# A gated cross-attention block: the weights' transfers are issued after the first context block has landed

### Which function is being tuned?

```python
def xattn(x, ctx):                      # both quantised to fp8 steps, in blocks
    xq = quant_dequant_act_1x128(x)     # one scale for each row and 128 columns
    wq = quant_dequant_weight_128x128(ctx)   # one scale for each 128x128 block
    return jnp.einsum('emk,enk->emn', xq, wq)

def h_bitlinear(x, w):                  # w is made ternary by its mean magnitude
    xq = act_quant(fwht(x))             # Hadamard transform, 8-bit codes
    wq = weight_quant(w)
    return jnp.einsum('bsh,oh->bso', xq, wq)

def ffn(h, w_gate, w_up, w_down):
    return h_bitlinear(silu(h_bitlinear(h, w_gate)) * h_bitlinear(h, w_up), w_down)

x = x + tanh(g_xattn) * xattn(layernorm(x), ctx)
x = x + tanh(g_ffn) * ffn(layernorm(x), w_gate, w_up, w_down)
```

### What does the change do?

The sync engine waits on the semaphore of the first context block (16 is the full count of one transfer) after it has issued x, the context and the Hadamard matrix, and ahead of its first weight transfer. Nothing else is changed.

```diff
             for k in range(KB):
                 sp.dma_start(tiles(ctx_sb[:, :], KB)[:, k, :], inputs[T + k]).then_inc(ctx_loaded[k], 16)
             sp.dma_start(had[:, :], hadamard).then_inc(had_loaded, 16)
+            sp.wait_ge(ctx_loaded[0], 16)
             for m, w in enumerate((w_gate, w_up, w_down)):
                 for k in range(QUARTERS):
                     sp.dma_start(quarter(raw, m, k), w[k]).then_inc(w_loaded[m][k], 16)
```

### What did one profiled run look like?

The page is one execution under the profiler, slowest core; times in us unless marked ns, Lnnn a source line. Parts: engine busy times, 40 slices in busy tenths (PEclk is TensorE's granted clock), DMA queues, the critical chain, the costliest instruction groups (busy, mean ns, idle before and its releaser), DMA issues.

```text
span 85.3 us, 1205 instructions; the slowest of 8 cores (84.6 to 85.3 us)
## 1 busy us (share of the span) xinstructions
PE 61.5 (72%) x334; PEld 40.7 (48%) x334; DVE 68.8 (81%) x156; ACT 70.2 (82%) x115; POOL 47.0 (55%) x70
## 2 busy tenths in 40 slices
PE   0000245199979978979899998999758996988920
PEld 0000124197524455855334795754627885437810
DVE  1044999997996887899999999999999989789240
ACT  1688479999993999989996899997999999869400
POOL 4002059999996999999704006609999636000000
PEclk9999999999999999999999999999999999999999
DMA  0959999999999999999997000000000000000321
GB/s 3 311 183 296 309 292 307 353 346 365 334 326 311 323 369 334 365 338 330 330 307 277 8 0 0 0 0 0 8 0 0 0 0 0 0 4 0 123 67 63
DMA packets 3465, 14.89 MB, mean 175 GB/s; under 512 B 386, under 2 KB 1154, under 8 KB 1922
## 3 DMA queue, kind: packets, MB, share of 16 engines
q1 hardware_dynamic: 3312, 14.75, 52.5%
q10 hardware_dynamic: 146, 0.07, 0.3%
HBM read 14.29 MB, written 0.52 MB: 174 GB/s over the span
## 4 chain that ended last, share of the span: by engine, by line
PE 25%; DVE 20%; POOL 16%; ACT 14%; issue 14%; DMA 5%; SPq 1%; DVEq 0%; POOLq 0%
PE bank L1258 8%; PE bank L1202 6%; DMA ctx_sb<-own_dram 5%; POOL ctx_sb L368 5%; ACT ternary L463 4%; ACT ternary L468 4%; POOL ternary L352 4%; POOL ctx_sb L360 4%; DVE cols L982 3%; ACT raw L580 2%; DVE lo L860 2%; POOL had_w L376 2%; PE bank L1160 2%; PE bank L1124 2%; PE bank L1161 2%
## 5 line engine op out<-in xcount | busy, mean ns | idle before, releaser
L463 ACT ACTIVATE ternary<-raw 128x2048 bf16<-128x2048 f32 (+1 forms) x11 | 18.4, 1673 | 0.0
L1202 PE MATMUL bank<-ternary,xqT 128*128 128x512 bf16 x64 | 15.5, 379 | 0.4 <-DVE ternary L794 0.4
L387 POOL TENSOR_SCALAR ternary<-ternary 128x2048 bf16<-128x2048 int16 (+1 forms) x6 | 10.7, 1790 | 6.2 <-DVE ternary L789 3.8
L468 ACT ACTIVATE ternary<-raw,cols 128x2048 int16<-128x2048 f32 (+1 forms) x7 | 11.5, 1636 | 1.8 <-DVE cols L781 1.8
L382 POOL TENSOR_SCALAR ternary<-raw,cols 128x2048 int16<-128x2048 f32 (+1 forms) x6 | 10.5, 1756 | 0.7 <-DVE cols L781 0.7
L1160 PE MATMUL bank<-had_w,hi 128*128 128x256 f32 (+1 forms) x32 | 9.6, 328 | 1.7 <-DVE lo L860 1.7
L1202 PEld LDWEIGHTS bank<-ternary,xqT 128*128 128x128 bf16 x64 | 5.9, 100 | 6.9 <-issue 1.0
L1161 PE MATMUL bank<-had_w,lo 128*128 128x256 f32 (+1 forms) x32 | 9.0, 309 | 0.0
L1153 PE MATMUL bank<-ctx_sb,stage 128*128 128x512 f32 x16 | 8.0, 621 | 0.7 <-POOL ctx_sb L368 0.7
L1105 PE MATMUL bank<-ident,cam 128*128 128x128 f32 x2 | 0.9, 460 | 10.2 <-DVE cam L696 10.2
L1160 PEld LDWEIGHTS bank<-had_w,hi 128*128 128x128 f32 x32 | 6.0, 189 | 3.4 <-DVE lo L860 3.0
(11 more groups left out here) (122 smaller groups left out, 155.9 us busy)
## 6 DMA issues: line engine op xcount, KB each, us to landing
raw<-w_gate_dram SPq DMA_DIRECT2D x4, 1024.0 KB, 13.6
raw<-w_up_dram SPq DMA_DIRECT2D x4, 1024.0 KB, 23.5
raw<-w_down_dram SPq DMA_DIRECT2D x4, 1024.0 KB, 32.0
ctx_sb<-own_dram SPq DMA_DIRECT2D x4, 256.0 KB, 6.3
x_sb<-own_dram SPq DMA_DIRECT2D x2, 256.0 KB, 3.3
out_dram<-x_sb SPq DMA_DIRECT2D x4, 128.0 KB, 2.2
ident<-identity_dram ACTq DMA_DIRECT2D x1, 64.0 KB, 3.4
had<-hadamard_dram SPq DMA_DIRECT2D x1, 64.0 KB, 6.9
```

The lines of the kernel that those rows point to most:

```text
L387: pool.tensor_scalar(piece(ternary, m, i), piece(quotient, m, i), 1.0, -1.0, ALU.min, ALU.max).then_inc(ternary_done[m][i], 1)
L463: act.activation(share(ternary, m, i), share(raw, m, i), ACT.Abs, accum_out=wpart[:, SHARES * m + i:SHARES * m + i + 1]).then_inc(summed[" ...
L468: act.activation(piece(quotient, m, i), piece(raw, m, i), ACT.Copy, scale=winv[:, m:m + 1]).then_inc(rounded["scalar"][m], 1)
L1202: last = pe.matmul(dst[:, :], xqT[:, k, P * t:P * (t + 1)], ternary[:, m, at:at + D], start=(k == 0), stop=(k == KB - 1))
```

### What were the times without the change?

| | before |
|---|---|
| time, median of 2 runs | 87.4 us |
| profiled execution, its own time | 87.11 us |
| span of its slowest core | 85.3 us |
| ScalarE busy | 70.2 us (82%) |
| VectorE busy | 68.8 us (81%) |
| TensorE busy (matmuls) | 61.5 us (72%) |
| GpSimd busy | 47.0 us (55%) |
| moved by the transfer engines | 14.89 MB |

### What was predicted before the run?

The prediction took the kernel to be bound at the start by a chain through the context's block maxima; cutting 1.1 us of VectorE's 1.19 us wait gave 87.4 - 1.1 = 86.3 us, range 85.4 to 87.6 us.

### Did it help?

Change in run time: +0.58%.

The changed kernel takes 87.75 us (median of 39 runs), the kernel before 87.25 us (median of 38 runs). The ratio is 1.0058, with a 95% interval of 1.0043 to 1.0073: a small loss of about 0.5 us, clear of the noise, where a gain of 1.1 us was forecast. The ratio leaves out, for both kernels, runs in which a die of the chip was in its slower state or which took over 1.5% more than the fastest of their kernel. Seven of the 39 runs of the changed kernel took 88.4 to 89.1 us; the kernel before had none between 87.7 and 90.7 us. They are taken up at the end of the experiments; without them the median of the changed kernel would be 87.70 us, so the loss does not hang on them.

What follows compares the result with a forecast made beforehand.

Steps and rivals of the forecast that it cites:

- gain of 1.1 us: Whole kernel: nearly all of VectorE's 1.19 us idle time before the second context block saved, giving 86.3 us from 87.4.
- the context blocks land late because the weights are issued while they are moving: Start: context takes 6.3 us from issue to landing, x 3.3 us; weights begin to be issued at 4.00 us.
- the wait of 1.19 us on the second block: Start, VectorE: idle from about 7.2 us until the second context block lands at 8.4 us; 1.1 us of it should go.
- the weights' first bytes at about 8 us: Transfer queue: x, context and Hadamard, 1.64 MB at some 300 GB/s, keep the engines busy until about 8 us.
- the maximum of the second block opens everything behind it: Start, VectorE: this maximum opens transpose, scales, ScalarE's scaling and GpSimd's work from 11.54 us, in the chain until 25 us.
- the weights' data shifts by only 0.5 us: Weight transfers: issue starts up to 2.4 us later, but little is lost, a shift of 0.5 us.
- the last up quarter is in at about 34 us: Up weights: 10.0 MB in at about 34 us, summed at 36.38 us, a slack of 2.3 us.
- a slack of 3.3 us: Gate weights: in at about 21.1 us by bytes moved; their last sum on ScalarE starts at 24.42 us, 3.3 us later.
- a gain at the start reaches the end: Start to end: slack remains after weights 0.5 us later and work 1.1 us earlier, so the gain shortens the whole time.
- The path to slower: Transfer queue runs dry, weights come 3 us later, up quarter lands at 37.1 us, sum starts 0.7 us later: 88.1 us.

### Why was the prediction wrong?

The main cause of the 0.5 us loss is that the weights land later and the context no sooner. The last quarter of the up weights lands at 36.6 instead of 35.8 us in the mean of the cores, and its sum, which is otherwise taken up at about 36.2 us, waits for it on 5 of 8 cores instead of 1; the last gate quarter lands at 24.1 instead of 23.2 us and is waited for on 3 cores instead of 1. Which of the two waits costs how much was not separated. With the changed kernel and 1 MB less ahead of the other weights (the first gate quarter not loaded) the time is 0.998 of the kernel before (0.995 to 1.000); with 1 MB less behind the up weights (the last down quarter not loaded) it stays at 1.008 (1.004 to 1.011), and the change alone measured 1.006. The first of these three was measured on another chip than the second, each against the kernel before on its own chip.

- The step that the context blocks land late because the weights are issued while they are moving, so that without the weights the wait of 1.19 us on the second block goes: this step failed, and it is the one that turned the sign. It took an issue for a transfer. The first weight was issued at 4.0 us, but its first packet moved at 8.3 us in the mean; between 4 and 8 us all 488 packets of the profiled core were smaller than a weight packet. With the weights held back until 9.2 us and later, the first two context blocks still landed at 7.1 and 8.2 us, against 6.9 and 8.0 us before. The gain of 1.1 us had next to nothing to come from. The prediction itself put the weights' first bytes at about 8 us, which came true, and which leaves them no way to hold up a block that lands at 8.0 us; the two statements were not set side by side. The wait of 1.19 us was also that of one core; the waits for context of the eight cores came to 0.3 to 1.4 us.
- The step that the maximum of the second block opens everything behind it: VectorE takes the maximum of the third block before it lets GpSimd go. On core 4 of the changed kernel the second block was taken up 0.7 us sooner, the third came at 10.4 us and was waited for, and GpSimd began only 0.14 us sooner (11.40 instead of 11.54 us).
- The step that the weights' data shifts by only 0.5 us, though the issue moves by 2.4 us: nearly right at the front, as the first weight packet moves 0.4 us later and the first gate quarter lands 0.5 us later. But the shift grows: 0.9 us at the last gate quarter, 0.8 us at the last up quarter.
- The step that the last up quarter is in at about 34 us, with a slack of 2.3 us: this term was mis-sized. It was read from the sum of bytes, as if the transfers completed strictly one after another at one rate. By the completion records the last up quarter lands at 35.8 us before (35.0 to 37.0 by core), so the slack to the sum at 35.9 to 36.5 us was about half a microsecond in the mean; core 0 had less than none, and core 3, where it landed at 36.2 us and was taken up at 36.21 us, none. On core 4, where the slack was read, it lands at 35.2 us and is summed at 36.38 us, a slack of 1.2 us. By the profile's GB/s slices some 10.5 MB had moved by 35.2 us (an estimate), half a megabyte more than the up weights and all ahead of them, so bytes of the transfers behind are among the 10 MB that were in at 34 us. The gate weights went the same way: a slack of 3.3 us was taken, and on core 4 the last quarter lands at 22.8 us and is summed at 24.42 us, 1.6 us later. The time to landing stood in the transfer rows all along: on the profiled core the median up quarter takes 23.5 us from issue, and its last one 26.9 us from about 8.3 us, which makes 35.2.
- The step that a gain at the start reaches the end: not tested, as there was no gain. A delay of the start does reach the end: on core 5 of the changed kernel's profile the first context block landed at 9.1 us, GpSimd began at 13.12 us, and the span was 87.0 us, 1.6 to 2.2 us over the other cores.
- The path to slower was named rightly (the up quarter comes late and its sum waits) and priced at 88.1 us for a shift of 3 us. The shift was 0.8 us and sufficed, because the slack was a quarter of what was believed. What it cost was mis-priced as well: with the weights held back until the fourth context block had landed, the last up quarter came at 39.2 us and the kernel took 1.048 of the kernel before, nearly all of it on the cores that waited 2.3 to 3.8 us for gate weights, which the prediction held safe.

Open is how a last up quarter 0.8 us later becomes 0.5 us on the slowest core: with the weights held back until the fourth context block had landed, three cores of the profiled run had it 1.3 to 2 us late, and their spans were at most 0.3 us over the mean of the kernel before on that chip.

The longest runs of the changed kernel are not explained either. In 7 of 39 runs (88.4 to 89.1 us) one or two cores show a mean granted clock of 0.98, as they do in none of the 50 runs of the kernel before for which it is listed; late weights that leave TensorE idle are the likely reason, but no such run was profiled. The median without them is 87.70 us.

Open, too, is whether the wait gives a small gain at the start that the late weights then eat: with the first gate quarter not loaded in either, the changed kernel measured 0.9977 and the kernel before 0.9998 of the full kernel before, with intervals that overlap.

### What carries over to other kernels?

Before transfers are held back to free the queue for others, look at which bytes move in that stretch (packet sizes, GB/s by window), not at when the issues stand: transfers issued later on the same queue may not move yet, and then holding them back only makes them later. Take the slack of a late transfer from its own landing, on every core, not from bytes over bandwidth; with 8 cores the time is that of the worst one. And to prove that late data is the cause, lighten the queue once ahead of the transfer in question and once behind it.

### What did the runs show of the hardware?

- A transfer issued at 4.0 us behind 1.6 MB of others on the same queue moved its first packet at 7.9 to 8.9 us.
- The transfer engines move little at 4 to 5 us (61, 84 and 23 GB/s on core 4 of the kernel before, of the changed one, and with the weights held back until the fourth context block had landed; 29 to 217 GB/s over the eight cores before), with no weight moving; single packets of 2 KB take over 1 us there, where 84 ns is the median.
- When the gate weights came so late that TensorE worked 0.51 of 4 us, it was granted 0.50 of its clock for the 3 us after. Another core of the same run, where it worked 1.51 of the same 4 us, kept the full clock. The Trainium skill, page "TensorE: Matmul & The Clock Gate", section "What's actually happening", says that the clock is set by how busy TensorE has recently been; this trace agrees, with the busy 0.51 of 4 us ahead of the fall.
